# Attention and a routed feed-forward layer on one core: another layout of scratch copies, another order of DMA issues, and value matmuls over 512 columns

### Which function is being tuned?

```python
x = x + xattn(layernorm(x), ctx, ctx)
x = x + ffn(layernorm(x), gate_w, w1, w2, w3, sw1, sw2, sw3)

def xattn(q, k, v):        # per batch, key head k, group member g
    scores = einsum('bkgsd,bktd->bkgst', qh, kh) / sqrt(16)
    return einsum('bkgst,bktd->bkgsd', softmax(scores), vh)

def ffn(x, ...):           # 8 experts, the best 2 of a token, and a shared one
    top_scores, top_idx = top_k(sigmoid(x @ gate_w.T), 2)
    y = einsum('eth,ehd->etd', silu(x @ w1) * (x @ w3), w2)
    return combine(y, top_scores, top_idx) + silu(x @ sw1) * (x @ sw3) @ sw2
```

### Which lines change?

Three things change. The scratch copies are laid out by unit, with the 48 rows of a unit in one dimension, and written in half-partition pieces: nine DMAs for each batch in place of five; the loads become plain copies of 48 rows. In SyncE's loop the row of maxima for unit u + 1 is sent ahead of the loads for units u and u + 3. The value matmuls of a step, issued before as two halves of 256 columns with two scores between them, are issued as one piece of 512 columns ahead of those two scores.

```diff
-    q_d = nc.dram_tensor("q_scratch", (B, DC, PLANES, P, S), F16).ap()
-    k_d = nc.dram_tensor("k_scratch", (B, PLANES, C, S), F16).ap()
+    q_d = nc.dram_tensor("q_scratch", (B, UN, PLANES * HD, G, S), F16).ap()
+    k_d = nc.dram_tensor("k_scratch", (B, UN, PLANES * HD, S), F16).ap()
...
-            STORED = 16 * 5
+            STORED = 16 * 9
...
                         for plane in ((0, 2), (1,))[a]:
-                            sp.dma_start(q_d[b, :, plane].rearrange("c p s -> p c s"), stage[:, b, a, 0:DC]).then_inc(s_stored[b], 16)
-                        planes = ((0, 2), (2, 3))[a]
-                        dst = k_d[b, planes[0]:planes[1]].rearrange("j p s -> p j s")
-                        src = stage[:, b, a, DC].unsqueeze(1).to_broadcast([P, planes[1] - planes[0], S])
-                        sp.dma_start(dst, src).then_inc(s_stored[b], 16)
+                            for i in range(2):
+                                src = stage[i * G * HD:(i + 1) * G * HD, b, a, 0:DC]
+                                dst = q_d[b].rearrange("(c i) r g s -> i c r g s", i=2)[i, :, plane * HD:(plane + 1) * HD]
+                                sp.dma_start(dst.rearrange("c f g s -> (f g) c s"), src).then_inc(s_stored[b], 16)
+                        for plane in ((0, 1), (2,))[a]:
+                            sp.dma_start(k_d[b, :, plane * HD:(plane + 1) * HD], stage[:, b, a, DC]).then_inc(s_stored[b], 16)
...
                         for h in range(HALF):
-                            src = q_d[b, k // 2, :, k % 2 * G * HD:(k % 2 + 1) * G * HD]
-                            src = src.rearrange("a (f g) s -> a f g s", g=G)[:, :, HALF * h:HALF * (h + 1)]
                             sp.dma_start(qs[rows_of(h), n].rearrange("r g s -> r (g s)"),
-                                         src.rearrange("a f g s -> a f (g s)")).then_inc(s_load[n], 16)
-                            sp.dma_start(ks[rows_of(h), n], k_d[b, :, k * HD:(k + 1) * HD]).then_inc(s_load[n], 16)
+                                         q_d[b, k, :, HALF * h:HALF * (h + 1)].rearrange("r g s -> r (g s)")).then_inc(s_load[n], 16)
+                            sp.dma_start(ks[rows_of(h), n], k_d[b, k]).then_inc(s_load[n], 16)
...
                     for u in range(UNITS):
+                        if u + 1 < UNITS:
+                            send_row(u + 1)
                         if u:
                             load_x(u)
                         if u + 3 < UNITS:
                             load_unit(u + 3)
-                        if u + 1 < UNITS:
-                            send_row(u + 1)
...
-                    def values(i, half):
+                    def values(i):
...
-                            last = nc.tensor.matmul(psO[32 * g:32 * g + 32, cols], va[:, u // UN * ST + t, k * VW:k * VW + 32],
-                                                    pr[:, t % 2, g, cols], start=(t == 0 and half == 0), stop=(t == ST - 1),
-                                                    skip_group_check=True)
-                        if half:
-                            last.then_inc(s_pv, 1)
+                            last = nc.tensor.matmul(psO[32 * g:32 * g + 32], va[:, u // UN * ST + t, k * VW:k * VW + 32],
+                                                    pr[:, t % 2, g], start=(t == 0), stop=(t == ST - 1))
+                        last.then_inc(s_pv, 1)
...
                         if i:
-                            values(i - 1, 0)
+                            values(i - 1)
                         scores(u, t, 2)
                         scores(u, t, 3)
-                        if i:
-                            values(i - 1, 1)
```

More of the change, by code:

```diff
@@ L323, in scores @@
                                          start=True, stop=True).then_inc(s_sready, 1)
-                    def values(i, half):
+                    def values(i):
                         u, t = i // ST, i % ST
[L327 to L331, removed]
-                        for g in range(G):
-                            last = nc.tensor.matmul(psO[32 * g:32 * g + 32, cols], va[:, u // UN * ST + t, k * VW:k * VW + 32],
-                                                    pr[:, t % 2, g, cols], start=(t == 0 and half == 0), stop=(t == ST - 1),
-                                                    skip_group_check=True)
-                        if half:
-                            last.then_inc(s_pv, 1)
+                        pe.wait_ge(s_sfree, s_at["exp", u, t, G - 1] + 1)
+                        if t == 0 and u:
+                            pe.wait_ge(s_ocopy, u)
+                        k = u % UN
+                        for g in range(G):
+                            last = nc.tensor.matmul(psO[32 * g:32 * g + 32], va[:, u // UN * ST + t, k * VW:k * VW + 32],
+                                                    pr[:, t % 2, g], start=(t == 0), stop=(t == ST - 1))
+                        last.then_inc(s_pv, 1)
                     pe.wait_ge(s_id, 5)
@@ L371, in _ @@
                             turn_max(u + 1)
-                    values(STEPS - 1, 0)
-                    values(STEPS - 1, 1)
+                    values(STEPS - 1)
                     turn_out(UNITS - 1)
```

### What did one profiled run look like?

How to read it: one execution, slowest core, us unless ns; L and a number is a source line. 1 busy time by engine, 2 the same in 40 slices (tenths; PEclk the granted TensorE clock), 3 DMA queues, 4 the chain that set the end, 5 groups by cost and what they waited for, 6 DMA issues and landing times. The chain is left out here.

```text
span 971.3 us, 17626 instructions
## 1 busy us (share of the span) xinstructions
PE 787.8 (81%) x5808; PEld 369.2 (38%) x5809; DVE 525.0 (54%) x889; ACT 463.9 (48%) x903; POOL 432.2 (44%) x324
## 2 busy tenths in 40 slices
PE   2459897887988779899666888889889899898891
PEld 1312222222222222222244454555555555555560
DVE  8978897967879578888175421222322222222220
ACT  4527786866767567778734222233322232222320
POOL 5658757686775767682000366321221111211211
PEclk9999999978989799989978898999999999999997
DMA  7561353525346253537083766534433434344355
GB/s 250 199 206 56 116 130 124 144 77 141 105 106 165 78 138 83 143 90 176 23 266 115 263 176 189 125 70 72 76 66 65 76 64 76 65 72 80 65 107 154
DMA packets 86357, 116.34 MB, mean 120 GB/s; under 512 B 39960, under 2 KB 51224, under 8 KB 86192
## 3 DMA queue, kind: packets, MB, share of 16 engines
q0 software_dynamic: 19248, 53.96, 25.3%
q1 hardware_dynamic: 66480, 61.42, 21.1%
q10 hardware_dynamic: 576, 0.26, 0.1%
HBM read 65.50 MB, written 54.18 MB: 123 GB/s over the span
## 5 line engine op out<-in xcount | busy, mean ns | idle before, releaser
L408 DVE TENSOR_REDUCE nmax<-psM 128x2 f32<-128x1024 f32 x256 | 302.0, 1220 | 68.6 <-PE psM L299 68.0
L483 ACT ACTIVATE pr<-psS 128x512 f32<-128x512 f32 x512 | 276.2, 592 | 111.3 <-PE psS L322 109.0
L984 POOL DMA_INDIRECT sum_scratch<-yo,num x55 | 85.8, 1560 | 281.9 <-ACT yo L1119 274.8
L333 PE MATMUL psO<-pr,va 128*32 128x256 f32 x2048 | 174.7, 415 | 7.9 <-ACT ot L497 7.1
L1035 PE MATMUL psH<-W,xh 128*128 (+1 forms) x440 | 142.0, 329 | 23.4 <-issue 20.9
L1035 PE MATMUL psU<-W,xh 128*128 (+1 forms) x440 | 142.0, 329 | 0.0
L299 PE MATMUL psM<-ks,qs 48*128 48x512 f16 x512 | 112.2, 423 | 28.4 <-DVE ob L422 20.2
L322 PE MATMUL psS<-qs,ks 49*128 49x512 f16 x512 | 110.9, 410 | 27.7 <-DMA qs<-nrow 27.7
L1106 ACT ACTIVATE sg<-psH 128x352 f32<-128x352 f32 x55 | 25.5, 464 | 206.1 <-PE psU L1035 191.6
L1225 DVE CAST num<-xt 128x1 int32<-128x1 f32 x55 | 8.4, 153 | 201.2 <-DMA sum_scratch<-yo,num 201.2
L558 POOL TENSOR_TENSOR W<-wst,w_scale 128x1408 f16<-128x1408 f32 (+2 forms) x36 | 71.9, 1997 | 96.5 <-DMA wst<-in_L_ffn_w_dram 90.2
(11 more groups left out here) (137 smaller groups left out, 916.7 us busy)
## 6 DMA issues: line engine op xcount, KB each, us to landing
xt<-slots_in_scratch SPq DMA_DIRECT2D x55, 258.0 KB
wst<-in_L_ffn_w_dram POOLq DMA_DIRECT2D x16, 704.0 KB, 9.9
slots_in_scratch<-zrow POOLq DMA_DIRECT2D x32, 322.5 KB, 6.6
q_scratch<-W SPq DMA_DIRECT2D x12, 512.0 KB, 4.8
qs<-q_scratch SPq DMA_DIRECT2D x64, 96.0 KB
slots_in_scratch<-xn SPq DMA_DIRECT2D x16, 258.0 KB, 3.7
W<-in_x_dram SPq DMA_DIRECT2D x16, 256.0 KB, 8.4
ob<-in_x_dram SPq DMA_DIRECT2D x32, 128.0 KB, 2.3
```

Source lines behind the costliest of these rows:

```text
L333: last = nc.tensor.matmul(psO[32 * g:32 * g + 32, cols], va[:, u // UN * ST + t, k * VW:k * VW + 32], pr[:, t % 2, g, cols], start=(t == 0 ...
L408: nc.vector.tensor_reduce(to, psM[:, at % 2], AX.X, ALU.max, negate=True).then_inc(s_mfree, 1)
L483: nc.scalar.activation(pr[:, t % 2, g], psS[at % 3][:], ACT.Exp, scale=SCALE / Q_SCALE).then_inc(s_sfree, 1)
L984: nc.gpsimd.indirect_dma_start(out=sum_d, out_offset=bass.IndirectOffsetOnAxis(ap=num[:, i % 2].bitcast(U32), axis=0), in_=yo[:, i % 2], i ...
```

### How fast was the old version?

| quantity | value |
|---|---|
| median time | 964.07 us |
| profiled execution, its own time | 973.1 us |
| its span | 971.3 us |
| TensorE busy over the span | 787.8 us (81%) |
| VectorE, ScalarE, GpSimd busy over the span | 525.0, 463.9, 432.2 us |
| VectorE maxima (L408) | 256 of 1220 ns; 68.6 us idle before them |
| ScalarE exponentials (L483) | 512 of 592 ns; 111.3 us idle before them |
| value matmuls (L333), 256 columns | 2048 records of 415 ns |
| from 425 to 440 us: TensorE, VectorE, ScalarE busy | 13.81, 14.17, 12.82 of 15 us |
| from 200 to 250 us: TensorE, VectorE, ScalarE busy | 43.66, 36.93, 33.77 of 50 us |
| granted TensorE clock in these two stretches | 1.00 and 0.84 |

### What was expected?

It took the attention stage as bound by three nearly equal chains on VectorE, ScalarE and TensorE, plus stalls on the row. Row, loads and longer chain gave 964 - 30 + 3 + 9 = 946 us, range 931 to 962.

### Faster or slower?

New time over old: 1.0237, so slower.

The kernel became slower: 991.54 us median (979.64 to 1001.23, 10 executions) against 965.18 us for the kernel before beside it (960.54 to 972.17, 10). The ratio is 1.0237, 95% interval 1.0187 to 1.0287. Ratios leave out the executions that stood more than 1.5% above the fastest of their kernel, and the profiled one of after (994.77 us, span 993.0 us) is one of these.

The account below looks back on a forecast made before the run.

Parts of the forecast that it names:

- The piece costs 0.43 us a step, of which 0.3 us a unit shows, 9 us in all: Attention stage: scores 2 and 3 behind all 512 columns lengthen the exponential-values chain to 2.77 us; adds 9 us.
- The row, sent first, no longer waits, and 30.3 us are removed: Attention stage: row issued some 3 us earlier, ahead of the loads, removes nearly all 30.3 us of TensorE's waits.
- The loads, some 4 us later, cost 3 us of new waits: SyncE's queue: loads moved behind the row, needed early in the next unit; 3 us of new waits allowed.
- The plain copies of 48 rows drain at least as fast, worth nothing by themselves: Loads on SyncE's queue: plain copies of 48 rows should drain at least as fast; no term in the sum.
- Nothing for the nine stores: Scratch stores at the start: nine instead of five, allowed nothing.
- GpSimd caps a larger gain: GpSimd's weight preparation, nearly done by 460 us, caps a gain larger than the forecast 946 us.
- The way to a slower kernel that the prediction named at 979 us: Attention stage: late loads stall TensorE 30 us, longer chain costs 0.46 us in 32 units; 979 us, slower given 0.12.

### Why was the prediction wrong?

The main cause of the slowdown is the value piece. Score 2 of a step (the third of its four), issued behind all 512 columns of the value matmuls, leaves ScalarE without work, and an undisturbed unit takes 12.05 us instead of 11.27. Over 31 units that is 31 x 0.78 = 24.2 us. The kernel before with this piece alone had the same 12.05 us and a ratio of 1.0199 (1.0081 to 1.0318), and the whole change with the values back in halves had 11.27 us and a ratio of 0.9872 (0.9799 to 0.9945). The second cause is the order of the DMAs: with the row sent first, TensorE waits for the loads. With score 2 issued ahead of the piece and the rest of the change kept, a unit took 11.34 us, but 38.1 us of waits on the loads kept the ratio at 1.0144 (0.9985 to 1.0303); with the loads ahead of the row as well it took 956.86 us beside 979.02. The loads ahead of the row with the piece as in the change was not run, so what the order alone costs there is not measured.

| kernel | undisturbed unit, us | first to last row, us | beyond 31 such units, us | wait on row, us | wait on loads, us | granted clock | ratio |
|---|---|---|---|---|---|---|---|
| before | 11.27 | 396.3 | 46.9 | 30.3 | none listed | 0.93 | 1 |
| layout alone | 11.27 | 355.6 | 6.2 | 7.5 | none listed | 1.00 | 0.9797 |
| layout and row first | 11.27 | 380.9 | 31.5 | 2.5 | 21.3 | 0.96 | 0.9872 |
| row first alone | 11.27 at best | 428.8 | 79.4 | 8.6 | 50.4 | 0.89 | 1.0218 |
| value piece alone | 12.05 | 416.3 | 42.7 | 36.6 | none listed | 0.94 | 1.0199 |
| the whole change | 12.05 | 420.4 | 46.9 | 6.8 | 26.9 | 0.94 | 1.0237 |
| the change, score 2 ahead of the piece | 11.34 | 413.5 | 62.0 | 5.9 | 38.1 | 0.91 | 1.0144 |
| the same, loads ahead of the row | 11.35 | 364.3 | 12.4 | 12.1 | none listed | 0.98 | 0.977, of medians |

The column "beyond" is the difference of the one before it and 31 times the first; the granted clock is the mean from the first to the last row. All but the ratio come from one profiled execution of each kernel, and the executions of one kernel differ by a per cent or more (965.2 us before, 973.1 when profiled). From kernel to kernel "beyond" grows as the clock falls: a wait costs more than its length, as the last section shows for one of them. In these executions the whole change has the 46.9 us of before beyond its units, so that its stage grew by little else than the units' 24.2 us (24.1). Against the change with halves it grew by 39.5 us, some 15 of them beyond the units, and why these come with the piece is not shown.

Step by step:

- *The piece costs 0.43 us a step, of which 0.3 us a unit shows, 9 us in all.* This step failed by its size: it was 0.78 us a unit, 24.2 us. The mechanism was right: scores start 1.00 us after the values, the figure that the prediction used without a row for it, where it was 0.57. The prediction allowed for slack between the longer chain of 2.77 us and a mean step of 2.82 us, and charged 0.3 us for the one step that also carries the copies of row and output on ScalarE. A mean is no slack. From the third exponential of one step, the first to need score 2, to that of the next, the step ahead of that one took 2.36 us and now 2.61, and it had no slack before; the step with the copies 2.98 and now 3.27, the 0.3 us that was charged; the other two together 5.92 and now 6.17 (2.60 and 3.57), the last of them waiting for VectorE's normalisation ahead of its values. Three lots of about a quarter of a us make the 0.78, and two of them were put at nothing.
- *The row, sent first, no longer waits, and 30.3 us are removed.* The wait on the row fell to 6.8 us. That part held, though the row's place was not needed for it: with the layout alone, the row still last, the wait was 7.5 us.
- *The loads, some 4 us later, cost 3 us of new waits.* This step failed: 26.9 us. The delay itself was right, 4.7 us in an undisturbed stretch: SyncE issues in order, and with the row first it stood 207.7 us in all in front of the row and not 24.1, and in the last part of each of these waits the loads behind it could have gone. The price was wrong, since it needed every load to land fast; the median landing was 2.2 us, but the one in front of a long wait took over 8. With the new layout and the values in halves, the row first instead of last turned 7.5 us of waits on the row into 2.5 us on the row and 21.3 us on the loads; in the old layout the row first alone brought 50.4 us on the loads and a ratio of 1.0218 (1.0090 to 1.0347). The prediction asked when the row was needed and gave the loads' deadline one clause.
- *The plain copies of 48 rows drain at least as fast, worth nothing by themselves.* This was undersized the other way. The layout alone took the wait on the row from 30.3 to 7.5 us with the row still behind the loads, and the ratio to 0.9797 (0.9681 to 0.9912). The issue of one load of keys by SyncE went from a median of 0.70 to 0.42 us. The Trainium skill, in the page "DMA: Bandwidth & Descriptors", section "Why a DMA increments its semaphore by 16 and not by 1", says that a DMA runs on the largest number of engines up to 16 that divides the slowest dimension larger than 1 of both sides. An estimate by that rule gives 3 engines for the old loads, whose source began with a dimension of 3, and 16 for the new ones, 48 rows on both sides. The packets in the traces agree: from 100 to 400 us at most 5 packets of 2048 bytes on SyncE's queue were under way at once in the kernel before, and up to 19 with the layout alone. That is a count of packets; no run here shows the number of engines.
- *Nothing for the nine stores.* The first row came at 65.00 us and not 65.09; they cost the attention stage nothing. GpSimd's first weight load moved from 61.14 to 67.47 us, which did not hold up the longer stage.
- *GpSimd caps a larger gain.* That held. With the layout alone the last row came 41 us earlier than before (420.38 against 461.38), but the next stage began at 458.77 us, after GpSimd's last fills had landed, and not at 484.56: 25.8 us of the 41 were paid out.

With the measured terms in place of the forecast ones the sum is 965.2 - 23.5 + 26.9 + 24.2 = 992.8 us. That it comes so near 991.54 is in part luck, as waits do not cost just their length. The way to a slower kernel that the prediction named at 979 us had both mechanisms: late loads that stall TensorE, and 0.46 us a unit for the chain. It was the better forecast, and it too took the price of the chain too low.

Why a load took over 8 us in a long wait is argued and not shown. In the trace of the change the DMA engines were 0.97 busy in the hole from 232.2 to 236.3 us, against 0.37 from 418 to 431 us, and seven of the eight holes in TensorE's work on the loads end 1.1 to 4.9 us after a weight load of 704 KB for GpSimd landed; these loads land 41 to 43 us apart. No run took that traffic away.

### What carries over to other kernels?

When a transfer with a wait of its own is moved forward in an in-order queue, whatever stands behind it inherits that wait (here 30.3 us of waits on the row became 8.6 us on the row and 50.4 us on the loads), so write down the deadline of each transfer that changes place, for a slow landing too. Before a long matmul group goes ahead of a short one, ask which engine lives on the short one; here one score ahead of the 512 columns gave back 0.7 of the 0.78 us. And price a longer chain at its worst steps, not against the mean step.

### What did the runs show of the hardware?

A wait cost TensorE more than its own length. After the hole of 4.03 us that ended at 236.26 us in the trace of the change, matmuls of 0.39 us took 0.61 and the value piece took 1.93 us where it takes 1.07. The unit with this hole took 17.56 us and the next one, without such a wait, 15.36: together 8.8 us more than two undisturbed ones. The windows of that trace show, after the busy time and count of PE, PEld, DVE, ACT and POOL, the granted clock, the DMA engines' busy share and GB/s:

```profile
232.20:236.30 4.10, 0.07 (x3) 0.04 (x2) 0.59 (x1) 1.06 (x3) 1.16 (x1) 0.91 0.97 308
236.30:249.00 12.70, 12.70 (x51) 2.36 (x53) 6.13 (x5) 5.68 (x12) 12.41 (x6) 0.50 0.13 35
249.00:252.00 3.00, 2.36 (x19) 0.57 (x19) 2.85 (x5) 1.21 (x3) 2.70 (x2) 0.96 0.17 44
```

```profile
418.00:431.00 13.00, 11.04 (x75) 2.78 (x71) 11.27 (x13) 9.77 (x20) 9.71 (x8) 1.00 0.37 101
```

Up to the hole and in the undisturbed stretch the clock was at 1.00, which is 2.4 GHz. It fell to 0.50, the lower level of 1.2 GHz, while TensorE stood still, and was at 0.50 until about 249 us, with TensorE busy throughout after the hole. With the layout alone, with 7.5 us of waits on the row, the mean from the first to the last row was 1.00; with the row first alone, with 59.0 us of waits on row and loads, it was 0.89.

The value matmuls of four groups, side by side on the array, let the next scores start after 0.57 us with 256 columns and after 1.00 us with 512, so that two halves cost TensorE only some 0.14 us more than one piece.
